# Rounding the second attention's probabilities in two half-size GpSimd instructions per head pair, with a semaphore count per head

**Trace summary.** How to read it: one execution, slowest core, us unless ns; L and a number is a source line. 1 busy time by engine, 2 the same in 40 slices (tenths; PEclk the granted TensorE clock), 3 DMA queues, 4 the chain that set the end, 5 groups by cost and what they waited for, 6 DMA issues and landing times.

```text
span 1165.1 us, 20872 instructions
## 1 busy us (share of the span) xinstructions
PE 855.0 (73%) x6926; PEld 564.6 (48%) x6927; DVE 790.6 (68%) x1559; ACT 453.4 (39%) x1000; POOL 640.3 (55%) x738
## 2 busy tenths in 40 slices
PE   4388587989881466777767877877879898888850
PEld 2266444557661234454444544554445576566630
DVE  6789669646555747777777777884787575555548
ACT  3353332223320046556656565664212243233310
POOL 3696567706772256777787766440000377777750
PEclk9699689999996557667676666765989899999985
DMA  6032232102334100001110000002000133333349
GB/s 231 26 88 63 75 100 63 45 12 84 106 105 145 50 13 14 20 14 27 28 36 23 17 1 1 2 1 73 6 1 1 41 107 102 107 105 105 107 132 302
DMA packets 50673, 75.03 MB, mean 64 GB/s; under 512 B 11079, under 2 KB 39947, under 8 KB 50591
## 3 DMA queue, kind: packets, MB, share of 16 engines
q0 software_dynamic: 13216, 37.52, 10.6%
q1 hardware_dynamic: 37375, 36.44, 10.1%
HBM read 51.45 MB, written 22.49 MB: 63 GB/s over the span
## 4 chain that ended last, share of the span: by engine, by line
POOL 33%; issue 19%; PE 17%; DVE 13%; POOLq 7%; ACT 4%; DVEq 3%; DMA 3%; SPq 0%; ACTq 0%
POOL rank_table L621 9%; PE PS L252 8%; POOL sb_xnf L614 8%; POOL sb_wk L1447 4%; PE PS L659 3%; POOLq L1318 2%; DVE sb_xnT L1203 2%; DVE sb_x_sb L794 2%; POOLq L1393 2%; DVE sb_xnf L524 2%; PE PS L1065 2%; DMA sb_xnf<-rank_table 2%; POOL sb_stg L1316 2%; POOL sb_region L1394 1%; ACT sb_wk L1143 1%
## 5 line engine op out<-in xcount | busy, mean ns | idle before, releaser
L614 POOL DMA_INDIRECT sb_xnf<-token_table,sb_ids x120 | 117.4, 978 | 196.3 <-DVE sb_dest L550 120.0
L252 PE MATMUL PS<-sb_region,sb_wkh 88*128 (+1 forms) x1440 | 210.7, 296 | 15.5 <-issue 10.0
L252 PEld LDWEIGHTS PS<-sb_region,sb_wkh 88*128 88x128 f16 (+1 forms) x1440 | 137.8, 98 | 69.8 <-issue 28.3
L1203 DVE TENSOR_REDUCE sb_xnT<-PS 128x2 f32<-128x1024 f32 x128 | 155.8, 1218 | 6.7 <-PE PS L1054 2.5
L621 POOL DMA_INDIRECT rank_table<-sb_wa,sb_dest x120 | 118.5, 988 | 38.9 <-issue 34.5
L252 PE MATMUL PS<-sb_xnT,sb_sgu 128*128 128x512 f16 x528 | 128.4, 396 | 0.6 <-DVE sb_lg L416 0.6
L1143 ACT ACTIVATE sb_wk<-PS,sb_xnT 128x512 f32<-128x512 f32 x128 | 87.4, 694 | 62.2 <-DVE sb_xnT L1203 62.2
L1208 DVE TENSOR_SCALAR sb_wkh<-PS 128x1024 f16<-128x1024 f16 x112 | 76.9, 687 | 47.5 <-PE PS L1077 47.1
L852 DVE COPY sb_wa<-PS 128x512 f32<-128x512 f32 x60 | 41.5, 691 | 94.2 <-DMA rank_table<-sb_wa,sb_dest 89.6
L659 PE MATMUL PS<-sb_sdn,sb_wkh 128*128 128x256 f16 (+1 forms) x576 | 73.2, 278 | 27.7 <-DVE sb_wkh L812 17.4
L1054 PE MATMUL PS<-sb_xnf 64*128 64x512 f16 x256 | 79.9, 504 | 16.8 <-ACT sb_xnf L1143 8.9
(11 more groups left out here) (263 smaller groups left out, 1826.5 us busy)
## 6 DMA issues: line engine op xcount, KB each, us to landing
sb_xnf<-rank_table SPq DMA_DIRECT2D x16, 512.0 KB, 5.5
sb_stg<-gu POOLq DMA_DIRECT2D x13, 352.0 KB, 3.6
token_table<-sb_xnf SPq DMA_DIRECT2D x16, 256.0 KB, 2.2
sb_xnf<-rank_table SPq DMA_DIRECT2D x16, 256.0 KB, 3.1
sb_stg<-gu SPq DMA_DIRECT2D x11, 352.0 KB, 3.0
sb_stg<-dn SPq DMA_DIRECT2D x21, 176.0 KB
sb_stg<-sgu SPq DMA_DIRECT2D x8, 352.0 KB, 6.2
sb_x_sb<-x SPq DMA_DIRECT2D x1, 2048.0 KB, 12.3
```

Of the source, the lines that this page charges most:

```text
L252: last = nc.tensor.matmul(out_, lhs(i, c), rhs(j, c), start=(c == 0 and n == 0 and not begun), stop=(c == C - 1 and n == 2 and not more))
L614: nc.gpsimd.indirect_dma_start(xg[l][:, 2 * (g % XR) + n, :], None, xw[l][:, :], bass.IndirectOffsetOnAxis(ap=ids[:, 2 * g + n:2 * g + n + ...
L1203: nc.vector.tensor_reduce(h_nb[u], PS[:, 2 * u:2 * u + 2, :], AX, ALU.max, negate=True).then_inc(h_max, 1)
```

**Timings so far.**

| what | value |
|---|---|
| median of three runs | 1164.31 us (1163.2 to 1165.35) |
| the profiled execution, its own time | 1166.83 us |
| its span | 1165.1 us |
| TensorE busy over the span | 855.0 us (73%) |
| GpSimd busy over the span | 640.3 us (55%) |
| between 540 and 600 us: busy TensorE, VectorE, ScalarE, GpSimd | 46.48, 46.75, 36.16, 44.91 us of 60 |
| between 720 and 780 us: the same | 48.85, 50.61, 41.14, 32.42 us of 60 |
| mean granted TensorE clock in these two stretches | 0.72 and 0.69 of full speed |
| one exponential, 128x512 (line 1143), mean | 694 ns |

**Computes.**

```python
def _fq_unsigned(x, axis):
    s = jnp.max(x, axis=axis, keepdims=True) / 255.0
    s = jnp.maximum(s, 1e-08)
    q = jnp.clip(jnp.round(x / s), 0.0, 255.0) * s
    return x + jax.lax.stop_gradient(q - x)
...
attn = jnp.einsum('bhqd,bhkd->bhqk', q, k)
attn = jax.nn.softmax(attn.astype(jnp.float32), axis=-1)
attn = _fq_unsigned(attn, axis=-1)
out = jnp.einsum('bhqk,bhkd->bhqd', attn, v)
```

**Patch.** GpSimd rounds each head by an instruction of its own, released by that head's exponentials and counted on its own. TensorE waits for head h's count ahead of that head's four transposes. The bytes rounded, the buffers, the order of the engines and all other stages stay.

```diff
             def values(s):
                 u = s % 2
-                at_least(pe, h_int, 0, s + 1)
                 wait_copied(pe, s - 1)
                 bank = PS[:, 4 + u, :].bitcast(F16)
                 for h in range(2):
+                    at_least(pe, h_int, 0, 2 * s + h + 1)
                     for k in range(KT):
                         last = nc.tensor.transpose(bank[:, (h * KT + k) * P:(h * KT + k + 1) * P],
                                                    h_p[s % NE][:, h, k * P:(k + 1) * P], idh[:, :])
...
             def integers(s):
-                at_least(pl, h_exp, 0, 2 * (s + 1))
-                nc.gpsimd.tensor_scalar(h_e[s % NE], h_e[s % NE], 255.0, MAGIC + RB_BITS, ALU.mult, ALU.add).then_inc(h_int, 1)
+                for h in range(2):
+                    at_least(pl, h_exp, 0, 2 * s + h + 1)
+                    nc.gpsimd.tensor_scalar(h_e[s % NE][:, h], h_e[s % NE][:, h], 255.0, MAGIC + RB_BITS,
+                                            ALU.mult, ALU.add).then_inc(h_int, 1)
```

**Effect.** Change in run time: -1.6%.

The changed kernel takes 1146.04 us (median of 8 runs, 1145.28 to 1149.87), the kernel before 1164.54 us (median of 8); the ratio is 0.9844, 95% interval 0.9822 to 0.9866, or 18 us less. The profiled execution of the changed kernel took 1147.51 us, its span is 1145.8 us.

A forecast was written before the change was run, and what follows sets the result against it. Bound: an in-order loop through all engines and, once a tile, a stretch where GpSimd has the longest queue. A 22 us gain from shorter links less 13 us of longer roundings gives some 9 us: 1,155 us, between 1,138 and 1,174.

The forecast's parts named there:

- in-order loop: Second attention: exponentials, rounding, transposes, copy and maxima, closed over about three steps, bound the stage; no engine is full.
- The shorter link: Where GpSimd waits for ScalarE: head 0 is rounded during head 1's exponential, shortening exponential to transposes by 0.7 us.
- extra GpSimd work: Each step's rounding: two halves of 617 ns for one of 1,044, plus a gap, add about 0.27 us.
- 13 us of price: Stretches where GpSimd works without a pause: each rounding lengthens the chain 0.27 us, about three steps, 0.8 us a tile.
- 22 us of gain: Steps where GpSimd waits for ScalarE: links shortened by 0.7 us give 1.4 us a tile, 22 us in all.
- six steps of a tile that wait: Some six of a tile's eight steps have GpSimd waiting for ScalarE, with one shortened link in three steps.
- 32 links: Waiting links counted as gain: one in three steps, over some six of a tile's eight steps, 0.7 us each.
- The way to the other side: GpSimd bounds most steps, about half its extra work reaches the end: about 1,176 us; chance of any slower result 0.25.
- the 35 us: All extra GpSimd work from rounding in two halves: about 0.27 us a step, 2.2 us a tile, over 128 steps.

**Why the prediction was right, and which term was too small.**

The main cause of the 18 us is the earlier rounding: GpSimd starts on head 0 while ScalarE still computes head 1's exponential. With both halves released only by both heads the kernel took 1187.49 us, 21 us more than before; with each head's rounding released by its own exponentials, and nothing else, it took 1154.2 us, 33 us less than that. Releasing each head's transposes on their own as well gave the last 7 us, to 1146.04 us. In the other order, with the transposes' own release first (1171.2 us), the earlier rounding was still worth 22 us. Each time the earlier rounding came with a higher granted clock of TensorE as well (0.67 to 0.77, and 0.67 to 0.76), which carries a part of these figures; the last but one point below sizes it.

- **What bounds the stage.** The forecast said: no engine, but an in-order loop from exponentials through rounding, transposes, copy and maxima, in which GpSimd and TensorE wait for each other. That held for the kernel before; over how many steps the loop closes was not measured. GpSimd's waits for ScalarE fell from 89.7 to 32.6 us although its work rose by 24.7 us (243.2 to 267.9 us in the stage), and the stage became 19.9 us shorter. It no longer holds so well after the change: in the first part of the stage GpSimd waited for ScalarE in only 1.24 of a tile's 21.84 us.
- **The shorter link.** The forecast was 0.7 us a link, by 0.42 us less rounding after the second exponential and half of the transposes done. Over the 41 steps in which GpSimd waited for ScalarE in both traces, the time from the end of ScalarE's second reading to the end of the transposes fell from 2.055 to 1.324 us on average, 0.73 us less, 0.40 us of it in the rounding. The size held. In one detail the picture could mislead: head 0's transposes never run during head 1's exponential, because a logits matmul that needs that exponential stands ahead of them in TensorE's order in every step; they run while head 1 is rounded.
- **The work per instruction.** The 0.27 us of extra GpSimd work a step was right (1.31 us for the pair against 1.04). The Trainium skill, page "GPSIMD Engine Reference", section 2.1 and the table of 3.1, describes a dispatch to the engine's cores ahead of each instruction. The runs agree with a fixed part, since two halves of 617 ns are 190 ns more than one whole of 1,044.
- **Where the extra work is paid.** The forecast laid 13 us of price on the stretches in which GpSimd works without a pause, about three steps a tile. This step is not borne out. With the two halves but neither early release the price was 21 us, and it was not larger where GpSimd has most to do. By the distance between the normalisations of one tile and the next (line 1215, in one trace each), the first seven tiles, with the queries and the splits of weights, grew by 1.2 us on average (22.9 to 24.1), the next five by 0.5, 0.5, 1.0, -0.3 and 1.2 us, and the last three, without splits, by 2.5, 1.7 and 1.5 us. The granted clock of those last three was lower than before (0.64, 0.73 and 0.50 for 0.76, 0.77 and 0.62), so their growth is not all price. That much of the price is paid on the link itself, where 1.31 us instead of 1.04 stand between exponential and transposes, fits this; it was not measured apart.
- **The sum.** Forecast: 22 us of gain less 13 us of price, 9 us; measured 18 us. The forecast took the two with some slack: six steps of a tile that wait and three that don't make nine of eight. Measured against the kernel that has the two halves and neither early release, the early releases together gave 39.5 us, against a price of 21 us, so both terms were too small and their errors partly cancel: that 1,155 us came within 9 us of 1146.04 us is in part luck. The terms are not quite alike, though. The forecast counted the longer rounding of a waiting link inside the link's gain; with it moved to the price (32 links x 0.27 = 9 us on both sides) the forecast reads 31 less 22. The price then comes out right, and the gain of the shorter link is the term that was too small, by some 9 us. Which part of it was too small stays open. GpSimd waited for ScalarE in 69 of the 128 steps before, where the forecast let 32 links count, but how many of the 69 held up the loop is not shown. Links at the lower clock may be worth more than 0.7 us: eight transposes took 0.62 us at a granted clock of 1.00, at 740 us of the kernel before, and 1.03 us at 0.50, at 563 us.
- **The clock.** The forecast left the granted clock as it was; it rose from 0.69 to 0.76 in the stage. One added matmul a step in the kernel before, which raised it to 0.80 and changed no release, made the kernel 0.53% faster, 6 us (interval 2 to 10 us). In proportion to the rise the clock's part in the 18 us is about 6 x 0.07 / 0.11 = 4 us, an estimate that leaves out what the added matmul itself cost. It fills some of the 9 us; the rest was not taken apart. At the same clock, 0.77, one tile, from normalisation to normalisation, took 22.55 us before and 21.84 us in the changed kernel, so a gain is there without the clock. In the changed kernel the first six tiles, measured in the same way, took 21.82 to 21.86 us each at clocks from 0.70 to 0.84: there the clock no longer set the time.
- **The way to the other side.** The forecast's slower case, GpSimd as the bound in most steps and about 1,176 us, did not come. (Half of the 35 us on top of 1164 us would be 1,182 us; the forecast's 1,176 us is lower without a stated reason.) How near it lay shows in the kernel with two halves and neither early release: the same extra work made it slower, at 1187.49 us.

**What to carry to other kernels.**

Splitting an instruction pays through what can start earlier, not through the split: here the split alone cost 1.8%, and one wait moved from "both heads" to "this head" turned that into a gain of 1.0%. Before splitting, read off the timeline whether the producer really hands over its halves at different times (here 0.67 us apart), and what stands ahead of the consumer's first half in its own order. Measure the price of the split alone: here it was 21 us, and no larger a tile where the engine was busiest. And look at the engine that took on the extra work afterwards: here GpSimd was left with 1.24 us of waiting in a tile of 21.84 us, so splitting further would probably give little there.

**What was not expected of the hardware.**

Adding work to TensorE made the kernel faster: with one unused 128x256 matmul a step the stage's granted clock rose from 0.69 to 0.80 of full speed, TensorE's busy time in it stayed (271.7 and 269.9 us) though it ran 124 more recorded matmuls, and the time fell from 1164.72 to 1159.76 us (ratio 0.9947, interval 0.9915 to 0.9979). Of TensorE's two levels, 1.2 and 2.4 GHz, it spent more of the stage at the higher; with three matmuls a step it was 0.88, and the time 1162.6 us.
